# Second kernel of a conditional convolution summed over all expert pairs on VectorE instead of partly on TensorE

**Profile.** One profiled execution on the slowest core, in us unless ns is written; L12 is line 12 of the kernel. 1 busy time (PEld: TensorE's weight loads), 2 busy tenths in 40 slices (PEclk: granted clock), 3 DMA queues, 4 the chain that ended last, 5 costly groups with the idle time before them and its releaser, 6 DMA issues. The chain is left out here.

```text
span 4183.3 us, 90642 instructions
## 1 busy us (share of the span) xinstructions
PE 3937.8 (94%) x28768; PEld 1510.3 (36%) x28768; DVE 2645.9 (63%) x4785; ACT 2283.7 (55%) x4045; POOL 1687.9 (40%) x1762
## 2 busy tenths in 40 slices
PE   6999969999999999999999599999699999999999
PEld 3555523333333333333333144444333333333333
DVE  5888757777777777777777366666444444444443
ACT  3555445555555555555555322222377777777776
POOL 4555324333333333343343333333244444444443
PEclk9999989999999999999999799999899999999999
DMA  1111100000000000000000267777200000000000
GB/s 62 54 54 55 39 35 11 11 11 11 11 11 6 11 10 11 11 11 11 6 11 11 52 113 117 117 117 115 58 24 23 15 23 23 23 23 23 23 16 11
DMA packets 171183, 143.63 MB, mean 34 GB/s; under 512 B 117456, under 2 KB 118416, under 8 KB 170320
## 3 DMA queue, kind: packets, MB, share of 16 engines
q1 hardware_dynamic: 166352, 132.93, 15.2%
q10 hardware_dynamic: 4608, 8.39, 0.7%
HBM read 98.57 MB, written 42.68 MB: 34 GB/s over the span
## 5 line engine op out<-in xcount | busy, mean ns | idle before, releaser
L287 POOL TENSOR_TENSOR F_total<-F_total,F_weighted 128x512 f32<-128x512 f32 x640 | 812.1, 1269 | 1665.6 <-DVE F_weighted L505 1105.7
L630 PE MATMUL F_h_bank<-F_xs,F_w_hi 128*128 128x512 f16 x3072 | 1176.6, 383 | 36.8 <-DVE F_hidden L485 36.6
L631 PE MATMUL F_h_bank<-F_xs,F_w_lo 128*128 128x512 f16 x3072 | 1165.3, 379 | 0.0
L641 PE MATMUL F_o_bank<-F_hidden,F_w_out 128*64 128x512 f32 x4096 | 1048.2, 611 | 2.2 <-ACT F_hidden L350 1.3
L485 DVE TENSOR_TENSOR F_hidden<-F_silu,F_h_bank 128x512 f32<-128x512 f32 x1024 | 697.8, 684 | 444.5 <-ACT F_silu L354 436.8
L350 ACT ACTIVATE F_hidden<-F_h_bank,F_b 128x512 f32<-128x512 f32 x1024 | 674.1, 688 | 274.8 <-PE F_h_bank L631 266.4
L354 ACT ACTIVATE F_silu<-F_h_bank 128x512 f32<-128x512 f32 x1024 | 609.7, 597 | 285.6 <-PE F_h_bank L631 285.2
L342 ACT ACTIVATE F_gate_bc<-F_bc_bank 128x512 f32<-128x512 f32 x768 | 457.2, 595 | 468.7 <-PE F_bc_bank L619 446.9
L630 PEld LDWEIGHTS F_h_bank<-F_xs,F_w_hi 128*128 128x128 f16 x3072 | 298.3, 97 | 601.4 <-issue 179.6
L1479 DVE TENSOR_TENSOR C_products<-C_y_bank,C_t 128x512 f32<-128x512 f32 x512 | 318.0, 684 | 221.3 <-PE C_y_bank L1541 221.3
L641 PEld LDWEIGHTS F_o_bank<-F_hidden,F_w_out 128*64 128x64 f32 x4096 | 225.5, 135 | 476.7 <-issue 367.0
(11 more groups left out here) (165 smaller groups left out, 4307.1 us busy)
## 6 DMA issues: line engine op xcount, KB each, us to landing
C_windows<-padded SPq DMA_DIRECT2D x256, 152.0 KB, 5.8
A_x_cm<-in_x SPq DMA_DIRECT2D x64, 128.0 KB, 2.7
A_x_half<-in_x SPq DMA_DIRECT2D x64, 128.0 KB, 2.6
rows<-A_out SPq DMA_DIRECT2D x32, 256.0 KB, 2.0
F_x<-rows SPq DMA_DIRECT2D x32, 256.0 KB, 2.8
rows<-F_y SPq DMA_DIRECT2D x32, 256.0 KB, 2.9
C_x<-rows ACTq DMA_DIRECT2D x32, 256.0 KB, 4.0
padded<-C_part SPq DMA_DIRECT2D x256, 32.0 KB, 2.1
```

The lines of the kernel that those rows point to most:

```text
L287: nc.gpsimd.tensor_tensor(total[:, c, :], total[:, c, :], weighted[:, k % 2, :], ALU.add).then_inc(added, 1)
L630: nc.tensor.matmul(dst, w_hi[m][:, w:w + 128], cols, start=True, stop=False)
L631: nc.tensor.matmul(dst, w_lo[m][:, w:w + 128], cols, start=False, stop=True).then_inc(h2_ready if m else h1_ready, 1)
L641: last = nc.tensor.matmul(o_bank[64 * e:64 * e + 64, kk % 2, :], w_out[:, column(u), :], hidden[:, u % ring, :], start=n < 2, stop=n >= up ...
```

**Starting point.**

| | us |
|---|---|
| median of 3 runs | 4185.51 (4181.75 to 4185.61) |
| profiled execution | 4185.09, span 4183.3 |
| TensorE (PE) busy in the span | 3937.8 (94%) |
| VectorE (DVE) busy | 2645.9 (63%) |
| ScalarE (ACT) busy | 2283.7 (55%) |
| GpSimd (POOL) busy | 1687.9 (40%) |

**Computes.**

```python
r = jax.nn.sigmoid(jnp.mean(x, axis=(2, 3)) @ router_w.T + router_b)     # one weight per image and expert
k = jnp.einsum('be,eoihw->boihw', r, w_bank)                             # a 3x3 kernel for each image
out = jax.nn.relu(_bn(_cond_conv(x, w1, r), g1, b1, m1, v1))
out = _bn(_cond_conv(out, w2, r), g2, b2, m2, v2)
return jax.nn.relu(out + x)                                              # x is normalised over channels first
```

**Change tried.** VectorE's `mix2` runs over all four pairs, one tensor_scalar and three scalar_tensor_tensor operations. `mixers` and GpSimd's `make_mixers` are gone, and TensorE's `mix2` is one product with `twin` for each half of the columns. The first operation of `mix1` on VectorE moves behind `split_act`, to the other three, and TensorE's `mix1` moves from behind the sixth tap of the second convolution to behind the eighth.

```diff
@@ -758,7 +758,6 @@
         bordered2 = sb("bordered2", [128, width, width], F16)
         router_z, logits = sb("router_z", [128, experts]), sb("logits", [128, experts])
         mix_pair = sb("mix_pair", [128, experts // 2])
-        mixers = sb("mixers", [128, 2, 128])
         part1, part2 = sb("part1", [128, cols]), sb("part2", [128, cols])
         w1_hi, w1_lo, w2_hi, w2_lo = ([sb(f"w{n}{q}", [128, cols], F16) for q in range(2)] for n in range(4))
         scaled, relued, summed = sb("scaled", [128, 512]), sb("relued", [128, 512]), sb("summed", [128, 512])
@@ -777,7 +776,7 @@
         n_kept = sem("n_kept")
         bordered1_ready = sem("bordered1_ready")
         z_ready, router_mm, logits_ready = sem("z_ready"), sem("router_mm"), sem("logits_ready")
-        pair_ready, mixers_ready, part2_step = sem("pair_ready"), sem("mixers_ready"), sem("part2_step")
+        pair_ready, part2_step = sem("pair_ready"), sem("part2_step")
         part1_step, mixed1, w1_hi_ready, w1_ready = sem("part1_step"), sem("mixed1"), sem("w1_hi_ready"), sem("w1_ready")
         mixed2, w2_hi_ready, w2_ready = sem("mixed2"), sem("w2_hi_ready"), sem("w2_ready")
         c1_done, act1_ready, act_hi_ready = sem("c1_done"), sem("act1_ready"), sem("act_hi_ready")
@@ -873,24 +872,13 @@
                 at_least(pool, out_turned, i)
                 nc.gpsimd.tensor_tensor(summed[:, :], relued[:, :], x_half[q][:, :], ALU.add).then_inc(summed_ready, 1)
 
-            def make_mixers(n):
-
-                pool.wait_ge(pair_ready, n * 2 + 2)
-                at_least(pool, mixed2, n)
-                nc.gpsimd.tensor_tensor(mixers[:, :, :], twin[:, :].unsqueeze(1).to_broadcast([128, 2, 128]),
-                                        mix_pair[:, 2:4].unsqueeze(2).to_broadcast([128, 2, 128]), ALU.mult
-                                        ).then_inc(mixers_ready, 1)
-
             def sample(i, q, half, first, left):
                 if left > 2:
                     norm(i + 3)
                 add_residual(i, q, half)
-                if left > 1:
-                    make_mixers(i + 2)
 
             for n in range(2):
                 norm(n)
-                make_mixers(n)
             norm(2)
             over_samples(pool, samples, sample)
 
@@ -925,9 +913,8 @@
 
             def sigmoid(n):
                 act.wait_ge(logits_ready, n + 1)
-                at_least(act, mixers_ready, n)
                 at_least(act, part1_step, n * 4)
-                at_least(act, part2_step, n * 2)
+                at_least(act, part2_step, n * 4)
                 of_parity = logits[:, :].rearrange("p (k e) -> p e k", e=2)
                 for e in range(2):
                     nc.scalar.activation(mix_pair[64 * e:64 * e + 64, :], of_parity[64 * e:64 * e + 64, e, :], ACT.Sigmoid
@@ -1048,9 +1035,10 @@
                 at_least(dve, mixed2, n)
                 nc.vector.tensor_scalar(part2[:, :], bank2[:, 0, :], mix_pair[:, 0:1], None, ALU.mult
                                         ).then_inc(part2_step, 1)
-                dve.wait_ge(part2_step, n * 2 + 1)
-                nc.vector.scalar_tensor_tensor(part2[:, :], bank2[:, 1, :], mix_pair[:, 1:2], part2[:, :],
-                                               ALU.mult, ALU.add).then_inc(part2_step, 1)
+                for k in range(1, 4):
+                    dve.wait_ge(part2_step, n * 4 + k)
+                    nc.vector.scalar_tensor_tensor(part2[:, :], bank2[:, k, :], mix_pair[:, k:k + 1], part2[:, :],
+                                                   ALU.mult, ALU.add).then_inc(part2_step, 1)
 
             def w1_low(n, q):
                 dve.wait_ge(w1_hi_ready, n + 1)
@@ -1080,12 +1068,11 @@
             def sample(i, q, half, first, left):
                 if left:
                     mix2(i + 1)
-                    mix1(i + 1, (0,))
                 split_act(i)
                 if left > 2:
                     row_sums(i + 3)
                 if left:
-                    mix1(i + 1, (1, 2, 3))
+                    mix1(i + 1, range(4))
                     w2_low(i + 1, 1 - q)
                 if left > 1:
                     route(i + 2)
@@ -1143,15 +1130,11 @@
 
             def mix2(n):
 
-                pe.wait_ge(mixers_ready, n + 1)
-                pe.wait_ge(part2_step, n * 2 + 2)
+                pe.wait_ge(part2_step, n * 4 + 4)
                 at_least(pe, w1_ready, n)
                 for h in range(2):
                     span = slice(h * (cols // 2), (h + 1) * (cols // 2))
-                    for k in range(2):
-                        nc.tensor.matmul(mix_bank[:, h, 0:cols // 2], mixers[:, k, :], bank2[:, 2 + k, span],
-                                         start=k == 0, stop=False)
-                    last = nc.tensor.matmul(mix_bank[:, h, 0:cols // 2], twin[:, :], part2[:, span], start=False, stop=True)
+                    last = nc.tensor.matmul(mix_bank[:, h, 0:cols // 2], twin[:, :], part2[:, span], start=True, stop=True)
                 last.then_inc(mixed2, 1)
 
             def mix1(n):
@@ -1186,10 +1169,10 @@
                 convolve(c2_bank, bordered2, w2_hi[q], w2_lo[q], range(3))
                 if left > 1:
                     turn_normed(i + 2)
-                convolve(c2_bank, bordered2, w2_hi[q], w2_lo[q], range(3, 6))
+                convolve(c2_bank, bordered2, w2_hi[q], w2_lo[q], range(3, 8))
                 if left:
                     mix1(i + 1)
-                convolve(c2_bank, bordered2, w2_hi[q], w2_lo[q], range(6, taps)).then_inc(c2_done, 1)
+                convolve(c2_bank, bordered2, w2_hi[q], w2_lo[q], range(8, taps)).then_inc(c2_done, 1)
 
             def turn_out(i):
                 pe.wait_ge(summed_ready, i + 1)
```

**After the run.** New time over old: 1.0103, so slower.

The kernel after takes 4228.03 us (median of 4 runs), the kernel before 4183.66 us in the same comparison: a ratio of 1.0103, interval 1.0083 to 1.0122, so 44 us slower. One of the four runs took 4543.02 us at a granted clock of 0.842, where the other three had 0.982 or 0.983, and is left out of the ratio. The profiled execution of the kernel after has a span of 4224.9 us against 4183.3, and most of the 41.6 us between the two arises in the convolution stage.

What follows compares the result with a forecast made beforehand. VectorE's own loop, with its wait for the sigmoid, was taken as the bound: 14.83 + 2.1 - 0.24 - 0.2 = about 16.5 us a sample, 30 x 1.66 = 50 us more, so 4,235 us, range 4,217 to 4,254.

Steps and rivals of the forecast that it cites:

- TensorE's saving: Convolution stage: eight passes of 415 ns a sample, 2.34 us, come off TensorE, which then waits with about 12.4 us of work.
- the wait for the sigmoid: VectorE's queue, each sample: its first product waits 1.56 us for ScalarE's sigmoid, and this stays whatever slack TensorE gets.
- the way to the faster side: VectorE's 1.56 us wait shrinks, a sample takes about 13.9 us, the kernel ends near 4,157 us; chance of faster 0.05.
- The size of an added sum: Each of two scalar_tensor_tensor operations added to VectorE takes 1,021 ns, 2.04 us a sample plus some 0.06 for semaphores.
- The part given back: On VectorE, each sample: the 0.24 us wait for ScalarE and perhaps 0.2 us on the first kernel's first operation come off.
- the first of the sums: VectorE's second kernel: this operation keeps its 1.71 us, since the GpSimd addition beside it stays.
- the rival in which it falls when the scaling goes: VectorE's 1.71 us operation falls to 1.02 us without GpSimd's scaling of the matrices; part of the faster case, chance 0.05.
- the later place of the first kernel's product on TensorE: TensorE's product after eight taps instead of six stays inside TensorE's new slack.
- The sum: Convolution stage: 14.83 us a sample becomes about 16.5, 1.66 us more over about 30 samples, 50 us in all.

**Why the prediction was right, and which of its terms were off.**

**The main cause.** The added work lies on VectorE's own loop. In each sample VectorE does its operations in order and then waits 1.56 us for a sigmoid that hangs on its own last large operation (the scaling of the second convolution: ScalarE's ReLU waits for it, and the sigmoid comes behind that ReLU). That loop had about 0.2 us of slack before. The second kernel's sums now take 3.42 us for three, where the one of before took 1.71 us, and the sample went from 14.83 to 16.09 us, 1.26 us over some 30 samples, or 38 us; the stage ended 37.3 us later. Two kernels that differ in nothing but the two added sums show it most directly: with neither TensorE's eight passes nor GpSimd's scaling, and in the order of before, the kernel took 4184.82 us without the sums and 4222.54 us with them, 37.7 us more. With the two sums left out of the kernel after, in its new order, the kernel took 4206.11 us against 4228.03, and the sample 15.37 us. It stops there because the first operation of the first kernel's sum now stands behind the split of the activations, on a second loop (first convolution, ReLU, copy, split, VectorE's queue, low part of the first kernel) that was 14.8 us long before and is 15.4 with that operation in it. The order alone is therefore worth 21 us without the sums (4206.11 against 4184.82), but only some 4 to 6 us with them (the stage ended 4.0 us earlier and the kernel took 4222.54 against 4228.03), since then VectorE's own loop is the longer one.

**That TensorE's saving would be worth nothing** was right, and it was the step on which the sign hung, since TensorE was busy for 99.35% of the time between 300 and 400 us. In the kernel before with the eight passes and GpSimd's scaling left out and nothing added, TensorE's busy share fell to 86.49% and the kernel took 4184.82 us, ratio 1.0003 (0.9993 to 1.0012). In the kernel after with the eight passes put back, the sample took 16.10 us against 16.09. So TensorE's work did not set the time before or after, though before it lay within about 0.1 us a sample of what did: 99.35% of a sample is 14.7 us, against the 14.8 us of the second loop. The saving itself was smaller than the 2.34 us that the prediction took off, and the rest larger than its 12.4 us: TensorE's busy time fell from 14.7 to 13.05 us a sample, 1.7 us. The busy time of the group of the eight passes counts stretches in which their neighbours ran too: before, the mix of the second kernel took 3.15 us of TensorE from its first product to its last, in the kernel after 1.24 us. As the saving bought nothing, this did not touch the forecast. The Trainium skill, "Perfetto Trace Analysis", section "Identifying the Most-Contended Engine", says that the busy share of the matrix products is not a good measure of how close TensorE is to its roofline, and the runs agree that 99.35% was no sign of the limit: 1.9 us a sample of that busy time taken out gained 0.05 us. It has one judge TensorE by the work done against the peak and by the busy share of its weight loads, 56.38% here, and take the engine with the highest occupancy as the most contended, which by that reading is VectorE with 85.39%. The runs agree as far as the kernel after goes: its time fell when VectorE's sums or VectorE's wait for the sigmoid got shorter. Before, VectorE's share alone did not tell it either: 0.35 us off VectorE's queue went into a longer wait at the split.

**That the wait for the sigmoid would stay and count** was right. It is 1.56 us before and after, and the way to the faster side, in which it shrinks, did not come. With the logits and the sigmoid moved ahead of the second ReLU the wait vanished, the sample fell to 15.38 us and the kernel to 4202.81 us. The prediction put busy time and this wait at 14.83 us but for about 0.5; by its own shares, 12.66 and 1.56 us, 0.6 us was left.

**The size of an added sum was off.** The prediction took 1.02 us for each, the mean of the first kernel's sums, and 2.1 us for both. That mean mixes two at 0.82 us with one at 1.48 us that begins while GpSimd subtracts the row means from the next image (its centring). The two added sums run beside nothing of GpSimd's; up to the split the three sums of the second kernel take 3.45 us where one, with no wait, took 1.64 us to the next start, so the two cost 1.81 us, 0.29 us less than forecast.

**The part given back was somewhat larger** than forecast, 0.55 us a sample in place of 0.44: 0.24 us of the wait at the split, as forecast, and 0.31 us for the first kernel's first operation, of the order of the 0.35 us by which it fell, from 0.86 to 0.51 us, where 0.2 was taken. With only GpSimd's scaling and TensorE's products with it left out of the kernel before it took 0.51 us as well, so that scaling was what had slowed it. The prediction compared it with a like operation at 0.65 us, which is itself slowed (0.52 us in the kernel with the sigmoid moved ahead).

**That the first of the sums would keep its 1.71 us beside GpSimd's addition** was right, and the rival in which it falls when the scaling goes was wrong: 1.71 us after. With that addition cut to 64 of 512 columns every sum of the second kernel took 0.82 us and the kernel 4201.69 us.

**That the later place of the first kernel's product on TensorE would cost nothing** was not tested by itself. Put back together with VectorE's moved operation it gave the 4 to 6 us named above, in samples that took 15.99 us on average and not 16.09.

**The sum.** The forecast of 1.66 us a sample gave 50 us and 4,235; by the measured 1.26 us it would have been 38 us and about 4,223. In the stage the forecast was thus 12 us too high, since both mis-sized terms, the price of the sums and the part given back, err to that side. The measured time, 4228.03 us, lies only 7 us below the forecast, because about 4 us more came up where no instruction changed: the stages behind the convolution took 3650.0 us in the trace before and 3654.4 in the one after, and 3646.4 to 3658.0 us in eight traces with the same code. That the total came nearer than its one term is luck. What the prediction did not have is the second loop. It took VectorE's own loop as the one that set 14.83 us and read 0.24 us of wait at the split as a small item to be given back; that wait was the sign of the loop that had set the time before. The sum held because it took this wait off as slack of VectorE's loop, which with two sums more is the longer one.

**What to carry to other kernels.**

An engine that is busy for 99% of the time need not be the one that sets it, and work taken off it can be worth nothing. Before moving work off it, follow the last releaser back from an instruction to the same one of the sample before, on every engine, and compare the lengths of the loops, here 14.6 and 14.8 us, with TensorE's busy time at 14.7. Loops this close also hide each other: without the two sums the new order cost 21 us, with them some 4. A wait that hangs on the waiting engine's own last operation is part of its loop and no slack, so work moved to that engine costs its whole duration once that loop is the longest. Price an added instruction by the median and the maximum of the like ones rather than by their mean, and ask what it will run beside.

**What the runs showed of the hardware.**

VectorE and GpSimd held each other up. A scalar_tensor_tensor of 128 x 576 f32 with both inputs in SBUF takes 0.82 us alone, 1.48 us when it begins during GpSimd's centring and 1.71 us when it begins during its addition of the residual. GpSimd in the timeline of the kernel after (scaling by the inverse deviation, addition, centring):

```profile
342.80 1.05 POOL L866 TENSOR_TENSOR A_norm<-A_norm,A_row 128x512 f32<-128x512 f32 x1
343.80 1.49 POOL L873 TENSOR_TENSOR A_summed<-A_relued,A_x_half 128x512 f32<-128x512 f32 x1
...
350.34 1.62 POOL L856 TENSOR_TENSOR A_norm<-A_rows,A_row 128x512 f32<-128x512 f32 x1
```

VectorE's first sum starts at 344.19 us, the addition beside it ends at 345.29 us, and the sum ends 1.71 us after its start, at 345.90, 0.61 us after the addition: it was stretched by 0.89 us over an overlap of 1.10 us. The Trainium skill, "SBUF — State Buffer", section "Who interferes with whom", says that a VectorE instruction with two inputs in SBUF and a GpSimd instruction that reads SBUF exclude each other, and that the later one blocks and does not share; the trace agrees, with nearly the whole overlap added to the later one. That every sum of the second kernel fell to 0.82 us when the addition was cut short shows that it was this neighbour and no cost of the wait on the operation ahead.

Which of the two began first decides which is held up. The first of the first kernel's sums, from 350.24 to 351.06 us, lies beside the centring for 0.72 us and takes 0.82 us, since it began ahead of it; the second begins at 351.09 us, within it, and takes 1.48 us. GpSimd is held up in its turn. In the kernel with the sigmoid moved ahead of the ReLU, its scaling by the inverse deviation begins 0.31 us after a sum of VectorE that takes its plain 0.82 us, and takes 1.40 us in place of 1.05:

```profile
344.88 1.40 POOL L866 TENSOR_TENSOR A_norm<-A_norm,A_row 128x512 f32<-128x512 f32 x1
```

The effect reaches operations with one large input too. A tensor_scalar of 128 x 576 f32 took 0.51 us alone, and 0.86 us beside GpSimd's scaling of the matrices, which fell to 0.51 with that scaling left out. The one that begins a sample takes 0.64 us. GpSimd's scaling by the inverse deviation still runs for 0.34 us when it begins. The length of the addition is not the cause, since it took 0.64 us with the addition cut short as well, and it took 0.52 us in the kernel with the sigmoid moved ahead, where it began before that scaling; its wait of 1.56 us was gone there too, so the cause of these 0.13 us is read from the rows and not shown by a run of its own.

The amounts on VectorE fit one reading, worked out from these rows. An operation of VectorE that begins within one of GpSimd is longer by what is left of GpSimd's span, less about 0.2 us: 0.89 us for 1.10, 0.66 for 0.87, 0.35 for 0.54 and 0.13 for 0.34. With the addition cut short 0.15 us of it was left when the sum began at 346.37 us, and the sum took 0.82 us, not stretched at all.
